# Queries, keys and values as three fp32r products of split tokens and weights

## The chip, the cores and the metric

The kernel runs on one core of a Trainium2 chip. The metric is the device time of one execution in microseconds (us). The five instruction streams of the core run side by side and meet at semaphores: TensorE (PE, with its weight loads as PEld), VectorE (DVE), ScalarE (ACT), GpSimd (POOL) and SyncE (SP), which here only issues DMAs.

## The reference

Inputs are x (32 batches, 256 tokens, 128 features), an adjacency matrix adj (256 x 256) and weights. First comes a graph network: `h = relu(adj @ (x @ Wg0 + bg0))`, then `h = relu(adj @ (h @ Wg1 + bg1))`, then four LSTMs over windows of 1 to 4 tokens, each of which overwrites the last token of its windows. Then

```python
x = _layernorm(x + gnn(x, adj, ...))
qkv = x @ W                                   # W: 128 x 384
q, k, v = ...                                 # 4 heads of 32
scores = einsum('bhid,bhjd->bhij', q, k) / sqrt(32) + mask   # -inf where adj == 0
out = einsum('bhij,bhjd->bhid', softmax(scores), v)
x = _layernorm(x + out)
```

Everything is fp32. The output has the shape of x.

## The kernel before

Stage one (graph network) handles units of 512 tokens, stage two (LSTM) units of up to 512 windows in two slots, stage three (attention) one batch of 256 tokens in each round. Products of the first two stages are made from fp32r operands: a value is split in a high part (a copy rounded to fp32r) and a low part (value minus high part), and `product3` adds hi x hi, hi x lo and lo x hi in PSUM. The attention stage uses plain fp32 matmuls and fp32 transposes against an identity. In the trace an fp32 matmul is two records, a transpose and an fp32r matmul one.

The attention stage runs rounds r = 0 to 35, written by `batch_rounds`: rounds 0 to 6 and 27 to 35 are unrolled, rounds 7 to 26 are a hardware loop of two rounds a turn. Each engine has its own list for a round and goes through it strictly in order. Batches are in flight at once: in round r, batch r has its masks and exps, batch r+1 its tokens transposed (yT) and its q, k and scores made, batch r-1 its probabilities transposed (probT) and multiplied with v (o), batch r-2 its output turned back and added, batch r+4 and r+5 their sums and layer-norm statistics.

ScalarE's list for a round: copy oT of r-2 (L1015), copy yT of r+1 (L1019), exps of head 0 (two, L998), first exp of head 1, copy of q and k of r+1 (L1027), second exp of head 1, exps of heads 2 and 3 with the probT copies of heads 2 and 3 (L1007) and the copy of v (L1036) between them. The first exp of a head waits for both of its masks.

VectorE's list: reciprocal (L1068), two masks with a minimum (L1049) for head 0, two for head 1, probT copies of heads 0 and 1 of batch r-1 (L1057), masks of heads 2 and 3, attn (L1081), the sum of tokens (L1088), statistics and moments (L1095, L1102, L1113). A mask is an instruction with an accumulator read behind it.

TensorE's list: transposes of y of r+1 (L1153), transposes of probabilities of heads 0 and 1 (L1142), q and k of r+1 (L1160, two matmuls of 256 columns), transposes of oT (L1166) and of hsum (L1174), transposes of probabilities of heads 2 and 3 (head 2 waits for VectorE's probT copy of head 0, head 3 for that of head 1), v of batch r (L1183, two matmuls of 128 columns), scores of r+1 (L1128, they wait for all eight masks of round r), o of batch r-1 (L1197).

yT, q and k, and v pass through one PSUM bank (`PSUM_QKV`) in turn. Batch 0 has its yT, q and k made ahead, in the last LSTM steps (the functions `early`), from plain fp32. Names of tiles are those of the memory they reuse: bg_adj is yT's first slot, graph_rows q and k's first slot, adjT hsum.

Of the kernel before, what the change touches and what calls it, by code (L numbers as in the profile page):

```python
# [30 lines left out]
F32 = mybir.dt.float32  # L31
F32R = mybir.dt.float32r
# [3 lines left out]
P = 128  # L36
# [11 lines left out]
def graph_kernel(nc, x, adj, Wg0, bg0, Wg1, bg1, Wih, Whh, bih, bhh, Wqkv, out):  # L48
# [17 lines left out]
    with ExitStack() as top:  # L66
# [17 lines left out]
        mask_made = sem("mask_made")  # L84
        adj_loaded = sem("adj_loaded")
        wqkv_loaded = sem("wqkv_loaded")


        adjT = sb("adjT", [P, C, T], F32)
        bg0_adj = sb("bg0_adj", [P, T], F32)  # L90
        graph_rows = sb("graph_rows", [P, 4, D], F32)
        wg0, wg1, bg0_rows, bg1_rows = (graph_rows[:, k] for k in range(4))

        hsum = adjT
        stats = sb("stats", [P, 2, 2 * C, 6], F32)
        moments = sb("moments", [P, 2, 2 * C, 2], F32)
        eps_col = sb("eps_col", [P, 1], F32)
# [2 lines left out]
        y_centred = sb("y_centred", [P, C, D], F32)  # L100
        rstd = sb("rstd", [P, 2 * C], F32)
        y_in = adj_nat[:].rearrange("p s (c d) -> p s c d", d=D)
        yT = [bg0_adj]
        qk = [graph_rows[:].rearrange("p k d -> p (k d)")]
        s_hsum = sem("s_hsum")
        s_hT = sem("s_hT")
# [27 lines left out]
        with ExitStack() as st:  # L134
            w_hi = sb("w_hi", [P, SKIPS, 2, G4], F32R, st)
            w_lo = sb("w_lo", [P, SKIPS, 2, G4], F32R, st)
            adjT_hi = sb("adjT_hi", [P, C, T], F32R, st)
            adjT_lo = sb("adjT_lo", [P, C, T], F32R, st)
            wg0_hi = sb("wg0_hi", [P, D], F32R, st)
            wg0_lo = sb("wg0_lo", [P, D], F32R, st)  # L140
            bias_nat = sb("bias_nat", [SKIPS * GATES, 2, P], F32, st)
# [286 lines left out]
            def _(act):  # L428
# [81 lines left out]
                def early(position):  # L510
                    if position == 7:
                        act.wait_ge(s_yT, 1)
                        act.wait_ge(s_y, LEAD)
                        act.activation(yT[0][:], bank[:, SPARE, 0:T], ACT.Copy).then_inc(yT_made, 1)

                lstm_steps(gates, cell_tanh, early)
                act.wait_ge(s_qk, 1)
# [3 lines left out]
            def _(dve):  # L521
# [134 lines left out]

                dve.wait_ge(wqkv_loaded, 16)
                dve.tensor_scalar(wqkv[:, 0:D], wqkv[:, 0:D], -SCALE, None, ALU.mult).then_inc(wq_scaled, 1)
                lstm_steps(cell_state, hidden_state, early)
                token_moments(3)  # L660

            @block.tensor
            def _(pe):
# [148 lines left out]
                def early(position):  # L812
                    if position == 6:
                        pe.wait_ge(y_staged[0], 16)
                        pe.wait_ge(s_y, LEAD - 1)
                        for c in range(C):
                            last = pe.transpose(bank[:, SPARE, c * P:(c + 1) * P], y_in[:, 0, c, :], ident[:])
                        last.then_inc(s_yT, 1)
                    if position in (2, 4, 6):
                        first = position - 2  # L820
                        for n in range(first, min(first + 2, LEAD)):
                            pe.wait_ge(s_hsum, n + 1)
                            wait(pe, s_y, first)
                            o = T if n == LEAD - 1 else (n - first) * T
                            for c in range(C):
                                last = pe.transpose(bank[:, SPARE, o + c * P:o + (c + 1) * P],
                                                    hsum[:, n % 2, c * P:(c + 1) * P], ident[:])
                            last.then_inc(s_hT, 1)
                    if position == 7:
                        pe.wait_ge(wq_scaled, 1)  # L830
                        pe.wait_ge(yT_made, 1)
                        pe.wait_ge(s_y, LEAD)
                        for j in range(2):
                            last = pe.matmul(bank[:, SPARE, j * T:(j + 1) * T], wqkv[:, j * D:(j + 1) * D],
                                             yT[0][:], start=True, stop=True)
                        last.then_inc(s_qk, 1)

                        pe.wait_ge(gate_done[0], gates_before(SKIPS, ITERS[SKIPS], 0))
                        for _ in range(16):
                            pe.matmul(bank[:, 0, 0:P], ident[:], ident[:], start=True, stop=True)  # L840
# [4 lines left out]
        with ExitStack() as st:  # L845
# [1 line left out]
            centred = sb("centred", [P, C, D], F32, st)  # L847
            result = sb("result", [P, 2, C, D], F32, st)

            yT.append(sb("yT1", [P, T], F32, st))  # L850
            qk.append(sb("qk1", [P, 2 * T], F32, st))
            v = sb("v", [P, 2, C, D], F32, st)
            neg_max = sb("neg_max", [P, 2, C * HEADS], F32, st)
# [17 lines left out]

            out_centred = sem("out_centred", st)

            s_v = sem("s_v", st)
            v_made = sem("v_made", st)
            s_scores = sem("s_scores", st)
# [110 lines left out]
            @block.scalar  # L987
            def _(act):

                def scores_exp(r, slot, h, c):  # L990
                    if here(r):
                        if (h, c) == (0, 0):
                            wait(act, inv_made, r - 1)
                        if c == 0:
                            act.wait_ge(max_made, (r * HEADS + h + 1) * C)
                        col = c * HEADS + h
                        p = prob[:, slot, c, h, :]
                        ins = act.activation(p, p, ACT.Exp, scale=-1.0, bias=neg_max[:, slot, col:col + 1],  # L998
                                             accum_out=prob_sum[:, slot, col:col + 1])
                        if c == C - 1:  # L1000
                            ins.then_inc(exp_done, 1)

                def probT_copy(n, h):
                    if here(n):
                        act.wait_ge(s_probT, n * 4 + h + 1)
                        wait(act, s_o, n)
                        act.activation(probT[:, h].rearrange("p c t -> p (c t)"), bank[:, PSUM_PT + h % 2, :],  # L1007
                                       ACT.Copy).then_inc(probT_act, 1)

                def batch_round(r, slot):  # L1010
                    nxt = 1 - slot
                    if here(r - 2):
                        act.wait_ge(s_o, r - 1)
                        wait(act, s_oT, r - 2)
                        act.activation(oT[:], bank[:, PSUM_O, 0:T], ACT.Copy).then_inc(oT_made, 1)  # L1015
                    if here(r + 1):
                        act.wait_ge(s_yT, r + 2)
                        wait(act, s_v, r)
                        act.activation(yT[nxt][:], bank[:, PSUM_QKV, 0:T], ACT.Copy).then_inc(yT_made, 1)  # L1019

                    scores_exp(r, slot, 0, 0)
                    scores_exp(r, slot, 0, 1)
                    scores_exp(r, slot, 1, 0)
                    if here(r + 1):
                        act.wait_ge(s_qk, r + 2)
                        wait(act, s_scores, r)
                        act.activation(qk[nxt][:], bank[:, PSUM_QKV, :], ACT.Copy).then_inc(qk_made, 1)  # L1027
                    scores_exp(r, slot, 1, 1)
                    probT_copy(r - 1, 2)
                    scores_exp(r, slot, 2, 0)  # L1030
                    probT_copy(r - 1, 3)
                    scores_exp(r, slot, 2, 1)
                    if here(r):
                        act.wait_ge(s_v, r + 1)
                        wait(act, s_o, r - 1)
                        act.activation(v[:, slot].rearrange("p c d -> p (c d)"), bank[:, PSUM_QKV, 0:C * D],  # L1036
                                       ACT.Copy).then_inc(v_made, 1)
                    scores_exp(r, slot, 3, 0)
                    scores_exp(r, slot, 3, 1)

                batch_rounds(act, batch_round)

            @block.vector
            def _(dve):
# [15 lines left out]
                def batch_round(r, slot):  # L1060
# [5 lines left out]
                    if here(r - 2):  # L1066
                        wait(dve, exp_done, (r - 1) * 4)
                        dve.reciprocal(inv_sum[:, slot], prob_sum[:, slot]).then_inc(inv_made, 1)  # L1068
                    mask_and_max(r, slot, 0)
                    mask_and_max(r, slot, 1)  # L1070
                    probT_copy(r - 1, 0)
                    probT_copy(r - 1, 1)
# [44 lines left out]

            @block.tensor
            def _(pe):
                def scores(r, slot):  # L1120
                    if here(r):
                        pe.wait_ge(qk_made, r + 1)
# [23 lines left out]
                def batch_round(r, slot):  # L1146
# [8 lines left out]
                    prob_transposes(r - 1, nxt, 0)  # L1155
                    prob_transposes(r - 1, nxt, 1)
                    if here(r + 1):
                        pe.wait_ge(yT_made, r + 2)
                        for j in range(2):
                            last = pe.matmul(bank[:, PSUM_QKV, j * T:(j + 1) * T], wqkv[:, j * D:(j + 1) * D],  # L1160
                                             yT[nxt][:], start=True, stop=True)
                        last.then_inc(s_qk, 1)
                    if here(r - 2):
                        pe.wait_ge(oT_made, r - 1)
# [14 lines left out]
                    if here(r):  # L1179
                        if here(r + 1):  # L1180
                            pe.wait_ge(qk_made, r + 2)
                        for c in range(C):
                            last = pe.matmul(bank[:, PSUM_QKV, c * D:(c + 1) * D], yT[slot][:, c * P:(c + 1) * P],  # L1183
                                             wqkv[:, 2 * D:3 * D], start=True, stop=True)
                        last.then_inc(s_v, 1)
                    scores(r + 1, nxt)
                    if here(r - 1):
# [10 lines left out]
                                                 start=(kc == 0), stop=(kc == C - 1))  # L1198
                        last.then_inc(s_o, 1)

                scores(0, 0)
                batch_rounds(pe, batch_round)

# [26 lines left out]
```

## Time and profile before

| | us |
|---|---|
| median of 3 runs | 573.48 |
| lowest, highest | 572.34, 573.98 |
| profiled execution | 572.98 |
| its span, first to last instruction | 571.2 |
| attention rounds 2 to 30, from ScalarE's oT copies | 373.19 to 552.41 |

The profiled execution is 0.5 us under the median. The mean granted clock of TensorE is 0.995 of full speed. Times in the rows are microseconds from the span's start. The third number of a group row behind the bar is the mean duration in ns. In the timeline a row is one instruction or a run of the same ones (xN), with its start, its duration, and in brackets the idle time of the engine before it and what ended that.

### The profile page before, as it was taken

The numbers are of one execution on the slowest core, as the hardware profiler recorded it, in microseconds if no ns is written. First come the engines' busy times: TensorE is split into PE (matmuls) and PEld (weight loads), VectorE is DVE, ScalarE is ACT, GpSimd is POOL, SyncE is SP. The second block draws the span as 40 slices with busy tenths as digits, with TensorE's granted clock in tenths as the row PEclk, the third lists the DMA queues.
The fourth block names the chain that finished last, engine by engine and source line by source line (L and its number), as shares of the span: only waits on it lengthen the run. The fifth ranks groups of instructions, "written<-read, shape, count | busy, mean of one in ns | idle before, by whom it ended". The sixth has DMA issues, their size and how long they took to land. (4 is left out here: it accounts for less than half of the span.)

```text
span 571.2 us, 12647 instructions
## 1 busy us (share of the span) xinstructions
PE 537.5 (94%) x3719; PEld 437.3 (77%) x3719; DVE 449.4 (79%) x1271; ACT 440.1 (77%) x1089; POOL 324.1 (57%) x376
## 2 busy tenths in 40 slices
PE   7899996988999999999999999899999999999983
PEld 7799995755777789888877777777877877777761
DVE  2567773888777877777765788799999999999982
ACT  2677775888666676675856655699999999999992
POOL 2554541466544442423422567658888888888646
PEclk9999999999999999999999999999999999999998
DMA  7900000000000000000000000001111111111101
GB/s 203 288 4 2 1 1 1 1 1 1 1 0 0 1 1 2 1 0 1 0 2 0 1 9 10 29 21 38 48 46 37 37 55 37 37 46 46 49 21 37
DMA packets 18727, 15.91 MB, mean 28 GB/s; under 512 B 1248, under 2 KB 16000, under 8 KB 18688
## 3 DMA queue, kind: packets, MB, share of 16 engines
q1 hardware_dynamic: 18048, 15.14, 8.9%
q8 instruction: 21, 0.34, 0.3%
q10 hardware_dynamic: 640, 0.28, 0.2%
q14 instruction: 18, 0.15, 0.1%
HBM read 7.03 MB, written 4.19 MB: 20 GB/s over the span
## 5 line engine op out<-in xcount | busy, mean ns | idle before, releaser
L998 ACT ACTIVATE prob<-prob,neg_max 128x256 f32<-128x256 f32 x256 | 141.8, 592 | 0.1
L500 ACT ACTIVATE gate<-bank,bias_half 128x512 f32<-128x512 f32 (+2 forms) x164 | 108.0, 673 | 11.1 <-DVE hid L621 8.3
L666 PE MATMUL bank<-h_hi,w_hi 128*128 128x512 f32 (+2 forms) x230 | 92.6, 403 | 6.8 <-ACT gate L500 4.2
L386 POOL TENSOR_TENSOR ax_lo<-hid,ax_hi 128x512 fp32r<-128x512 f32 (+2 forms) x32 | 48.1, 1503 | 87.4 <-DVE ax_hi L625 87.4
L1049 DVE CUSTOM_DVE_ANT_0 prob<-bank,masked 128x256 f32<-128x256 f32 x256 | 91.5, 414 | 3.3 <-PE bank L1128 3.3
L667 PE MATMUL bank<-h_lo,w_hi 128*128 128x512 f32 (+2 forms) x230 | 91.0, 396 | 0.0
L668 PE MATMUL bank<-h_hi,w_lo 128*128 128x512 f32 (+2 forms) x230 | 90.9, 395 | 0.0
L386 POOL TENSOR_TENSOR h_lo<-hid,h_hi 128x512 fp32r<-128x512 f32 (+2 forms) x34 | 54.1, 1592 | 62.3 <-DVE h_hi L625 62.3
L621 DVE SCALAR_TENSOR_TENSOR hid<-gate,h1b 128x512 f32<-128x512 f32 (+2 forms) x66 | 54.6, 828 | 41.5 <-ACT h1b L507 21.0
L507 ACT ACTIVATE h1b<-cell 128x512 f32<-128x512 f32 (+2 forms) x66 | 39.7, 614 | 60.0 <-DVE cell L611 47.2
L998 ACT ACTIVATION_READ_ACCUMULATOR prob<-prob,neg_max 128x1 f32 x256 | 73.1, 285 | 0.0
L1142 PE MATMUL bank<-ident,prob 128*128 128x128 f32 x512 | 67.0, 273 | 0.3
L666 PEld LDWEIGHTS bank<-h_hi,w_hi 128*128 128x128 f32 x230 | 43.3, 188 | 21.8 <-ACT gate L500 8.4
L1142 PEld LDWEIGHTS bank<-ident,prob 128*128 128x128 f32 x512 | 57.7, 141 | 2.0 <-issue 1.7
L500 ACT ACTIVATE gate<-bank,bias 128x512 f32<-128x512 f32 (+2 forms) x66 | 44.0, 667 | 10.1 <-PE bank L668 9.8
L668 PEld LDWEIGHTS bank<-h_hi,w_lo 128*128 128x128 f32 x230 | 43.4, 189 | 10.1
L666 PE MATMUL bank<-ax_hi,w_hi 128*128 128x512 f32 (+2 forms) x128 | 49.6, 387 | 1.6 <-POOL ax_lo L386 1.6
L667 PEld LDWEIGHTS bank<-h_lo,w_hi 128*128 128x128 f32 x230 | 43.4, 189 | 8.8
L667 PE MATMUL bank<-ax_lo,w_hi 128*128 128x512 f32 (+2 forms) x128 | 49.2, 385 | 0.0
L668 PE MATMUL bank<-ax_hi,w_lo 128*128 128x512 f32 (+2 forms) x128 | 49.2, 384 | 0.0
L1057 DVE COPY probT<-bank 128x512 f32<-128x512 f32 x64 | 41.1, 684 | 4.2 <-PE bank L1142 4.0
L1007 ACT ACTIVATE probT<-bank 128x512 f32<-128x512 f32 x64 | 42.9, 671 | 1.3 <-PE bank L1142 1.3
(131 smaller groups left out, 1278.5 us busy)
## 6 DMA issues: line engine op xcount, KB each, us to landing
adj_nat<-res SPq DMA_DIRECT2D x32, 128.0 KB, 2.0
out_dram<-result SPq DMA_DIRECT2D x32, 128.0 KB, 1.8
res<-in_x_dram SPq DMA_DIRECT2D x1, 512.0 KB, 7.3
adj_nat<-in_adj_dram SPq DMA_DIRECT2D x1, 256.0 KB, 3.2
res<-in_x_dram SPq DMA_DIRECT2D x1, 256.0 KB, 5.5
wqkv<-in_L_gnn_W_dram SPq DMA_DIRECT2D x1, 192.0 KB, 8.8
graph_rows<-in_L_gnn_Wg_dram ACTq DMA_DIRECT2D x2, 64.0 KB, 4.9
graph_rows<-in_L_gnn_bg_dram ACTq DMA_DIRECT2D x2, 64.0 KB, 6.1
```

The costliest lines, as they stand in the source:

```text
L386: pool.tensor_tensor(dst, full, hi.bitcast(F32), ALU.subtract).then_inc(lo_done[slot], 1)
L500: act.activation(gate[:, slot, g, w], bank[:, bank_of(p, seq, slot, g), w], ACT.Tanh, bias=b, scale=1.0 if g == 2 else 0.5).then_inc(gate_ ...
L507: act.activation(cell_t[:, slot, w], cell[:, slot, w], ACT.Tanh, scale=0.5).then_inc(tanh_done[slot], 1)
L621: dve.scalar_tensor_tensor(hid[:, slot, w], gate[:, slot, 3, w], 1.0, cell_t[:, slot, w], ALU.add, ALU.mult).then_inc(hid_done[slot], 1)
L666: pe.matmul(out_ap, lhs_hi, rhs_hi, start=start, stop=False)
L667: pe.matmul(out_ap, lhs_hi, rhs_lo, start=False, stop=False)
L668: return pe.matmul(out_ap, lhs_lo, rhs_hi, start=False, stop=stop)
L998: ins = act.activation(p, p, ACT.Exp, scale=-1.0, bias=neg_max[:, slot, col:col + 1], accum_out=prob_sum[:, slot, col:col + 1])
L1007: act.activation(probT[:, h].rearrange("p c t -> p (c t)"), bank[:, PSUM_PT + h % 2, :], ACT.Copy).then_inc(probT_act, 1)
L1049: dve.tensor_tensor_reduce(prob[:, slot, c, h, :], bank[:, h, c * T:(c + 1) * T], masked[:, c, :], 1.0, 3.0e38, ALU.add, ALU.min, neg_max[ ...
L1057: dve.tensor_copy(probT[:, h].rearrange("p c t -> p (c t)"), bank[:, PSUM_PT + h % 2, :]).then_inc(probT_dve, 1)
L1142: last = pe.transpose(bank[:, PSUM_PT + h % 2, kc * T + c * P:kc * T + (c + 1) * P], prob[:, slot, c, h, kc * P:(kc + 1) * P], ident[:])
```

## The change

Queries and keys of batches 1 to 31, and values of batches 1 to 31, are made by `product3` from split operands. The weights wqkv are split once by VectorE ahead of the LSTM steps, into the memory of adjT_hi and adjT_lo, which are free by then and now last the whole kernel. ScalarE's yT copy writes the high part (fp32r) in place of fp32. VectorE gets a new instruction in each of rounds 0 to 30, between the masks of head 0 and those of head 1: it subtracts the high part from the PSUM bank and so makes the low part (`yT_lo`). It waits for ScalarE's copy; TensorE's q and k wait for it. Batch 0 keeps plain fp32 for q, k and v.

```diff
@@ setup
+        adjT_hi = sb("adjT_hi", [P, C, T], F32R)
+        adjT_lo = sb("adjT_lo", [P, C, T], F32R)
+        wqkv_hi, wqkv_lo = (a[:].rearrange("p c t -> p (c t)")[:, 0:3 * D] for a in (adjT_hi, adjT_lo))
-        yT = [bg0_adj]
+        yT = bg0_adj
@@ vector, ahead of lstm_steps
+                dve.wait_ge(wq_scaled, 1)
+                dve.tensor_copy(wqkv_hi, wqkv[:]).then_inc(wqkv_split, 1)
+                dve.wait_ge(wqkv_split, 1)
+                dve.tensor_tensor(wqkv_lo, wqkv[:], wqkv_hi.bitcast(F32), ALU.subtract).then_inc(wqkv_split, 1)
@@ attention, scalar
-                        act.activation(yT[nxt][:], bank[:, PSUM_QKV, 0:T], ACT.Copy).then_inc(yT_made, 1)
+                        wait(act, yT_split, r)
+                        act.activation(yT_hi[:, nxt], bank[:, PSUM_QKV, 0:T], ACT.Copy).then_inc(yT_made, 1)
@@ attention, vector
                     mask_and_max(r, slot, 0)
+                    if here(r + 1):
+                        wait_apart(dve, (yT_made, r + 2))
+                        dve.tensor_tensor(yT_lo[:, nxt], bank[:, PSUM_QKV, 0:T], yT_hi[:, nxt].bitcast(F32),
+                                          ALU.subtract).then_inc(yT_split, 1)
                     mask_and_max(r, slot, 1)
@@ attention, tensor
+                def product3(out_ap, lhs_hi, lhs_lo, rhs_hi, rhs_lo):
+                    pe.matmul(out_ap, lhs_hi, rhs_hi, start=True, stop=False)
+                    pe.matmul(out_ap, lhs_hi, rhs_lo, start=False, stop=False)
+                    return pe.matmul(out_ap, lhs_lo, rhs_hi, start=False, stop=True)
-                        pe.wait_ge(yT_made, r + 2)
+                        pe.wait_ge(yT_split, r + 1)
                         for j in range(2):
-                            last = pe.matmul(bank[:, PSUM_QKV, j * T:(j + 1) * T], wqkv[:, j * D:(j + 1) * D],
-                                             yT[nxt][:], start=True, stop=True)
+                            cols = slice(j * D, (j + 1) * D)
+                            last = product3(bank[:, PSUM_QKV, j * T:(j + 1) * T], wqkv_hi[:, cols], wqkv_lo[:, cols],
+                                            yT_hi[:, nxt], yT_lo[:, nxt])
...
-                            last = pe.matmul(bank[:, PSUM_QKV, c * D:(c + 1) * D], yT[slot][:, c * P:(c + 1) * P],
-                                             wqkv[:, 2 * D:3 * D], start=True, stop=True)
+                            o = bank[:, PSUM_QKV, c * D:(c + 1) * D]
+                            chunk = slice(c * P, (c + 1) * P)
+                            if isinstance(r, int) and r == 0:
+                                last = pe.matmul(o, yT[:, chunk], wqkv[:, 2 * D:3 * D], start=True, stop=True)
+                            else:
+                                last = product3(o, yT_hi[:, slot, chunk], yT_lo[:, slot, chunk],
+                                                wqkv_hi[:, 2 * D:3 * D], wqkv_lo[:, 2 * D:3 * D])
@@ ahead of the first scores
+                pe.wait_ge(wqkv_split, 2)
```

## Rows read from the trace of the kernel before

**Rows 1.** The page: busy time, share of the span and instructions by engine.
```profile
PE 537.5 (94%) x3719; PEld 437.3 (77%) x3719; DVE 449.4 (79%) x1271; ACT 440.1 (77%) x1089; POOL 324.1 (57%) x376
```

**Rows 2.** Timeline, ScalarE's oT copies: start, duration, engine, line, what, shapes, count.
```profile
373.19 0.38 ACT L1015 ACTIVATE oT<-bank 128x256 f32<-128x256 f32 x1
...
552.41 0.47 ACT L1015 ACTIVATE oT<-bank 128x256 f32<-128x256 f32 x1
```

**Rows 3.** Timeline of VectorE over two rounds of the attention stage.
```profile
508.66 0.20 DVE L1068 RECIPROCAL inv_sum<-prob_sum 128x8 f32<-128x8 f32 x1
...
515.08 0.20 DVE L1068 RECIPROCAL inv_sum<-prob_sum 128x8 f32<-128x8 f32 x1 [0.39 <-issue]
...
515.84 0.42 DVE L1049 CUSTOM_DVE_ANT_0 prob<-bank,masked 128x256 f32<-128x256 f32 x1
...
516.53 1.28 DVE L1057 COPY probT<-bank 128x512 f32<-128x512 f32 x2
...
518.76 0.42 DVE L1049 CUSTOM_DVE_ANT_0 prob<-bank,masked 128x256 f32<-128x256 f32 x1
...
519.11 0.42 DVE L1081 TENSOR_TENSOR attn<-bank,inv_sum 128x256 f32<-128x256 f32 x1
...
519.44 0.41 DVE L1088 SCALAR_TENSOR_TENSOR res<-bank,res 128x256 f32 x1
...
521.08 0.20 DVE L1068 RECIPROCAL inv_sum<-prob_sum 128x8 f32<-128x8 f32 x1
...
521.85 0.42 DVE L1049 CUSTOM_DVE_ANT_0 prob<-bank,masked 128x256 f32<-128x256 f32 x1
```

**Rows 4.** Timeline of ScalarE and TensorE in the same round.
```profile
516.96 0.50 ACT L998 ACTIVATE prob<-prob,neg_max 128x256 f32<-128x256 f32 x1
...
519.24 1.15 PE L1128 MATMUL bank<-graph_rows 32*128 32x256 f32 x16 [0.27 <-DVE neg_max L1049]
...
520.32 1.07 PE L1197 MATMUL bank<-probT,v 128*32 128x256 f32 x16
...
521.32 0.44 PE L1153 MATMUL bank<-ident,adj_nat 128*128 128x128 f32 x2
...
521.61 0.38 ACT L1015 ACTIVATE oT<-bank 128x256 f32<-128x256 f32 x1
...
521.87 0.38 ACT L1019 ACTIVATE yT<-bank 128x256 f32<-128x256 f32 x1
```

**Rows 5.** Timeline, starts that waited: an LSTM step and attention round 0.
```profile
101.02 0.62 ACT L507 ACTIVATE h1b<-cell 128x512 f32<-128x512 f32 x1
...
101.74 0.69 DVE L621 SCALAR_TENSOR_TENSOR hid<-gate,h1b 128x512 f32<-128x512 f32 x1 [0.62 <-ACT h1b L507]
...
361.66 0.44 PE L1153 MATMUL bank<-ident,adj_nat 128*128 128x128 f32 x2
...
362.13 0.38 ACT L1019 ACTIVATE yT<-bank 128x256 f32<-128x256 f32 x1 [4.49 <-PE bank L1153]
```

**Rows 6.** Timeline of TensorE: fp32r products, graph stage; fp32 ones, attention.
```profile
67.16 0.29 PE L667 MATMUL bank<-adjT_lo,x_hi 128*128 128x256 f32 x1
...
68.36 0.29 PE L668 MATMUL bank<-adjT_hi,x_lo 128*128 128x256 f32 x1
...
448.06 1.13 PE L1160 MATMUL bank<-yT,wqkv 128*128 128x256 f32 x4
449.03 0.38 PE L1166 MATMUL bank<-ident,oT 128*128 128x128 f32 x2
...
449.47 1.04 PE L1142 MATMUL bank<-ident,prob 128*128 128x128 f32 x8
450.34 0.61 PE L1183 MATMUL bank<-wqkv,bg_adj 128*128 128x128 f32 x4
450.88 1.15 PE L1128 MATMUL bank<-qk 32*128 32x256 f32 x16
```

**Rows 7.** Timeline of VectorE, the first LSTM step.
```profile
98.27 0.69 DVE L600 SCALAR_TENSOR_TENSOR cell<-gate 128x512 f32<-128x512 f32 x1 [2.68 <-ACT gate L500]
```

## What I predict, and why

> **What bounds the kernel now.** I read the busy shares first: over the whole span TensorE (PE) is the busiest, with VectorE (DVE) and ScalarE (ACT) behind it [rows 1]. The reader could stop there and call it a TensorE kernel. But the edited code runs in the attention stage, so I read that stage on the timeline, batch round by batch round. From round 2 to round 31, ScalarE's copy of oT starts at 373.19 and 552.41 us [rows 2]: 29 rounds in 179.22 us, 6.18 us each.
>
> Which engine sets 6.18? ScalarE's round has no gap: from the third exp of a round (516.96) to the next oT copy (521.61) it issues back to back [rows 4]. VectorE starts its reciprocal at 508.66, 515.08 and 521.08 [rows 3]: 6.42 and 6.00 us, and the only idle time is 0.39 at 515.08, "issue", which is the loop's turn once in two rounds. So VectorE works 6.0 us in a round plus 0.4 in every second one, mean 6.21, and ScalarE needs about 6.16. TensorE is not ahead of either: its scores at 519.24 waited 0.27 for VectorE's neg_max [rows 4]. Three engines are within 0.1 us of each other; VectorE has nothing spare in the loop.
>
> **The change, part by part.**
>
> *Split of the weights.* Two VectorE instructions over 384 columns, once, ahead of the LSTM steps. VectorE's next work there, at 98.27, follows 2.68 us of idle time [rows 7]. A 256-column tensor_tensor lasts 0.42 [rows 3]; 1.5 times that, twice, with two waits on itself, is an estimate of 1.3 to 1.5 us. It fits under the 2.68, which is ended by a ScalarE gate. Cost 0; without that cover 1.5 us, once. TensorE's wait for the split before the first scores comes some 260 us later: 0.
>
> *Scalar copy.* The yT copy keeps its shape and writes fp32r instead of fp32: 0. Its new wait for the low part of the batch before is met a round earlier: 0. Range of both, -0.1 to +0.1 us a round.
>
> *The low part on VectorE.* One tensor_tensor, PSUM source, 128x256, in rounds 0 to 30: 31 of them. The nearest row is the attn instruction, same kind, source and size: it lasts 0.42, and the next instruction starts 0.33 after it (519.11 to 519.44) [rows 3]. I take 0.34. By itself that makes VectorE's rounds 6.34 and 6.76. The Trainium skill (VectorE: DVE Perf Modes, "The DRAIN you can't avoid") says that the next operation doesn't start until the pipe is empty; by that the new instruction would cost its full 0.42 and the sum would be 31 x 0.08 = 2.5 us higher. The spacing of 0.33 behind a duration of 0.42 speaks against it here.
>
> *The new wait.* This is the larger term. The low part sits behind the two masks of head 0 and ahead of head 1's, and needs ScalarE's yT copy of the same round. VectorE reaches that place at 521.85 in the round shown [rows 3], while yT's copy starts at 521.87 and lasts 0.38 [rows 4]: 0.4 to 0.5 us too late, and VectorE was behind ScalarE by nearly all it can be there. Queued behind the waiting instruction are six masks, two probT copies, attn, the sum, the moments. For the last masks TensorE's scores wait, and behind them stand the value product with the probabilities and the next transposes of y, for which ScalarE's next yT copy waits. So a closed ring arises that before did not exist: yT copy, low part, masks, scores, o, y transposes, yT copy. Its length, link by link:
>
> - yT copy 0.38, and 0.10 from a ScalarE end to a waiting VectorE start (101.02 + 0.62 to 101.74) [rows 5]: 0.48
> - low part 0.34
> - first mask of head 1 to last mask of head 3, with both probT copies between: 515.84 to 518.76 [rows 3], 2.92
> - last mask to scores, a start that really waited: 518.76 to 519.24, 0.48 [rows 3, 4]
> - scores to o: 519.24 to 520.32, 1.08; o to y transposes: to 521.32, 1.00 [rows 4]
> - y transposes to yT copy, where the copy waited: 361.66 to 362.13, 0.47 [rows 5]
>
> Sum 6.77 us. ScalarE's oT copy does not lengthen it: o's matmuls last 1.07, the copy follows, and yT comes 0.26 behind it (521.61 to 521.87), 1.4 from o's start against 1.47 by the transposes. Two shorter rings lie beside it. ScalarE alone: yT copy and latency 0.48, low part 0.34, two masks with latency about 0.82, then from the third exp to the next oT 4.65 and 0.26 to yT: 6.55. VectorE alone: 6.34 and 6.76. The longest rules: 6.77, within a hair of VectorE's loop rounds.
>
> *TensorE.* An fp32 product of 256 columns is two records; both together (four records) run from 448.06 to 449.03, 0.97 [rows 6]. Fp32r products of 256 columns start 0.12 apart (67.16 to 68.36, ten) [rows 6]; six are 0.72, with the same 0.10 of first weight load 0.82: 0.15 less. It starts later, as it waits for the low part (about 0.35 to 0.45 later in the round), and is done before ScalarE wants it (the third exp moves too). The v product has 128 columns: four records from 450.34 to 450.88, 0.54. Fp32r of 128 columns stands in no row. Below: half of 0.12 each, 0.36 for six. Above: no better than a whole fp32 product of 128 columns, about 0.22 each, 1.3. I take 0.11 to 0.12 each, 0.7, as fp32 records of 128 columns start 0.11 apart (eight from 449.47 to 450.34) and fp32r ones of twice the width hardly further, so width isn't what sets that pace. Ahead of v stand head 3's transposes, which wait for VectorE's second probT copy. Counted from the round's oT copy: low part 0.75, second probT copy done 3.0, head 3's four transposes 3.1 to 3.5, v to 4.3; scores could go at 4.4, and the masks let them go at 4.5. Cost 0, with 0.1 us to spare. That is thin.
>
> **Sum.** Rounds 2 to 30: 29 x 6.77 = 196.3, against 179.2: +17.1. Round 0: the copy of yT waits for TensorE until 362.13 [rows 5], so the low part starts at about 362.6 and ScalarE's third exp is 0.15 late; the rest hides. Round 1: about +0.5 by the same ring. From round 31 on there is no low part: 0. Together +17.7. The profiled execution took 573.0 (span 571.2), 0.5 below the median of 573.5: **590.7 us, +3.1%.** The ring's links are read to 0.05 each, so 6.66 to 6.87 a round: 587 to 594.
>
> **Rivals.**
>
> *A. The v product in fp32r is slow (17%).* If 128 columns cost 0.22 each, v ends 0.6 later, 0.5 behind the masks, and the ring goes through TensorE: 7.25 us a round, 15 us more: 605. For it: no row shows so narrow an fp32r product. Against: fp32 records of the same width at 0.11.
>
> *B. Only VectorE's own time counts (9%).* If ScalarE runs far enough ahead that yT is copied when VectorE arrives, the price is 0.34 x 20 loop rounds, 6.8, and (6.34 - 6.18) x 9 others, 1.4: 581. Against it: ScalarE's yT copy itself hangs on TensorE's transposes behind o, so it can't run ahead.
>
> *C. The ring through TensorE is shorter than read, ScalarE's is left (8%).* 6.55 to 6.6 a round, with VectorE's 6.76 in the loop's turns: about 584 to 587.
>
> *D. TensorE is the bound and gets lighter (4%).* The busy share [rows 1] speaks for it. The q,k products give 0.15 back; v, at 0.06 a product, up to 0.54 - 0.36 = 0.18 more: at best 0.33 x 31 = 10 us, 563. It decides from the point where VectorE has more than 0.34 us free in each round and yT is there in time; the rows give it 0.2 on average. The Trainium skill (FP8 and Floating Point Precision, section "TensorE Precision Notes") counts true fp32 as four passes through the array, so three products would be three quarters of it; that would give 0.25 x (0.86 + 0.45) = 0.33 a round, an estimate. This trace shows fp32r products of 256 columns at 0.12 each, three of them 0.36, against 0.43 for the fp32 one (0.97 less the first weight load, halved) [rows 6]: a sixth saved, not a quarter.
>
> *E. No difference (2%).* All is hidden: 573.
>
> **How the numbers follow.** Forecast 60%, A 17%, B 9%, C 8%, D 4%, E 2%. The range 582 to 605 takes in the forecast, C and nearly all of A. A kernel whose runs lie within 0.3% of each other can tell 1.7 us from nothing: faster 0.04, same 0.03, slower 0.93.
>
> **What would show it.** Right: oT copies of ScalarE 6.7 to 6.8 us apart; VectorE idle 0.2 to 0.5 before the low part, released by ScalarE's yT; ScalarE idle before its third exp or its yT copy; scores released by neg_max; q,k records 0.12 apart. v's products 0.11 to 0.12 apart, and about 0.22 apart if A. Wrong: no idle time before the low part (B), or scores that start straight behind v (A). VectorE's split must lie ahead of 98.27 with the LSTM's first gates unmoved.

## The result, and the profile after

The changed kernel takes 592.9 us (median of 6 runs, 592.3 to 595.0) against 573.6 us (6 runs): ratio 1.0344, 95% interval 1.0329 to 1.0358. Slower by 19.3 us; forecast were 17.7. The busy shares on the page hardly tell that anything happened; TensorE is at 93% where it was at 94% [rows 1]:

```profile
PE 552.0 (93%) x3843; PEld 443.3 (75%) x3843; DVE 460.2 (78%) x1304; ACT 449.9 (76%) x1089; POOL 324.0 (55%) x376
```

The timeline does. ScalarE's oT copies of rounds 2 and 31, which answer to [rows 2]:

```profile
376.47 0.38 ACT L1024 ACTIVATE oT<-bank 128x256 f32<-128x256 f32 x1
...
574.41 0.38 ACT L1024 ACTIVATE oT<-bank 128x256 f32<-128x256 f32 x1
```

The 29 rounds between take 197.94 us, 6.83 each, against 179.22 and 6.18: +18.7. From the second copy to the end of the span it is 18.7 us, as before (18.8). Ahead of round 2 the profiled execution is 3.3 us later. Of that 2.5 had come about before the first scores (360.58 us before, 363.07 after). This execution, 594.95 us, is the slowest of the six, and in its first 125 us TensorE's granted clock is a little lower:

```profile
0.00:60.00 60.00, 53.98 (x387) 50.23 (x388) 32.76 (x46) 36.10 (x54) 26.66 (x28) 0.97 0.43 118
60.00:125.00 65.00, 57.92 (x344) 48.61 (x342) 45.21 (x64) 47.04 (x74) 27.41 (x20) 0.97 0.00 1
```

(Busy times of PE, PEld, DVE, ACT, POOL in a stretch, granted clock, DMA share, GB/s; both stretches of the kernel before have 1.00.) The change does nothing in these 125 us but the split of the weights, and the traces of the experiments show that the split isn't the cause of the 2.5 us. With 0.97 in the first stretch and 1.00 in the second, a kernel with the split reaches its first scores at 361.17 us ("The products without the instruction") and one without it at 361.32 ("Longer turns of the loop"). With 1.00 in both stretches the first scores come at 360.4 to 360.6, with one stretch at 0.97 at 361.2 to 362.1, with both at 363.07, in this execution alone. So 3.3 less 2.5 leaves 0.8 for rounds 0 and 1 (13.40 us from the first scores to round 2's oT copy, 12.61 before), and 18.7 + 0.8 is 19.5, beside 19.3 of the medians.

One round of the changed kernel, in order of time, with the ring that was forecast; it answers to [rows 3, 4]:

```profile
499.66 0.39 ACT L1029 ACTIVATE yT_hi<-bank 128x256 fp32r<-128x256 f32 x1
...
500.15 0.42 DVE L1082 TENSOR_TENSOR yT_lo<-bank,yT_hi 128x256 fp32r<-128x256 f32 x1 [0.42 <-ACT yT_hi L1029]
...
500.49 0.41 DVE L1059 CUSTOM_DVE_ANT_0 prob<-bank,masked 128x256 f32<-128x256 f32 x1
...
500.63 0.39 PE L1135 MATMUL bank<-yT_hi,adjT_hi 128*128 128x256 f32 x1
...
501.29 0.51 ACT L1007 ACTIVATE prob<-prob,neg_max 128x256 f32<-128x256 f32 x1 [0.27 <-DVE neg_max L1059]
...
501.44 0.38 PE L1186 MATMUL bank<-ident,oT 128*128 128x128 f32 x2
...
502.93 0.30 PE L1135 MATMUL bank<-adjT_hi,yT_hi 128*128 128x128 f32 x1
...
503.40 0.42 DVE L1059 CUSTOM_DVE_ANT_0 prob<-bank,masked 128x256 f32<-128x256 f32 x1
...
503.51 0.28 PE L1137 MATMUL bank<-adjT_hi,yT_lo 128*128 128x128 f32 x1
...
503.88 0.74 PEld L1147 LDWEIGHTS bank<-qk 32*128 32x128 f32 x16 [0.24 <-DVE neg_max L1059]
503.89 1.15 PE L1147 MATMUL bank<-qk 32*128 32x256 f32 x16
...
504.96 1.07 PE L1222 MATMUL bank<-probT,v 128*32 128x256 f32 x16
...
505.96 0.44 PE L1172 MATMUL bank<-ident,adj_nat 128*128 128x128 f32 x2
...
506.57 0.38 ACT L1029 ACTIVATE yT_hi<-bank 128x256 fp32r<-128x256 f32 x1
...
506.99 0.42 DVE L1082 TENSOR_TENSOR yT_lo<-bank,yT_hi 128x256 fp32r<-128x256 f32 x1
...
513.28 0.39 ACT L1029 ACTIVATE yT_hi<-bank 128x256 fp32r<-128x256 f32 x1
```

Read the bracket of the low part (L1082): VectorE sat idle 0.42 us until ScalarE's copy was there. The masks of head 1 start 0.34 behind it, ScalarE's third exp then waits 0.27 for their neg_max, and the scores' weight load waits 0.24 for the last neg_max. The whole ring lasts 499.66 to 506.57, 6.91 us, in this round. The next, which ends at 513.28, takes 6.71, so a pair has 6.81 each. In that next round the low part has hardly any idle time before it: VectorE has just stood still for 0.40 at the loop's turn, which comes once in two rounds, and reaches the wait that much later. In rounds 2 to 30 outside the loop, which have no turn, it is idle 0.34 to 0.99. The list of waits between 400 and 540 us, some 20 rounds, has the wait for yT 11 times; its rows are engine, tile, line, whom it waited for, us in total, times, longest:

```profile
PEld bank L1135 <- DVE yT_lo L1082: 8.0, 20, 0.4
DVE yT_lo L1082 <- ACT yT_hi L1029: 4.7, 11, 0.5
PEld bank L1147 <- DVE neg_max L1059: 4.5, 19, 0.2
```

### The profile page after: what moved, and what is told of

It is laid out like the page before. It is cut to its first block and busy times, and to the rows that moved or that the text cites. A ratio compares the mean times of both kernels' runs of the same rounds, so it can differ in the third digit from the quotient of the medians.

```text
span 593.1 us, 12960 instructions
## 1 busy us (share of the span) xinstructions
PE 552.0 (93%) x3843; PEld 443.3 (75%) x3843; DVE 460.2 (78%) x1304; ACT 449.9 (76%) x1089; POOL 324.0 (55%) x376
## 5 line engine op out<-in xcount | busy, mean ns | idle before, releaser
L1007 ACT ACTIVATE prob<-prob,neg_max 128x256 f32<-128x256 f32 x256 | 128.1, 503 | 6.5 <-DVE neg_max L1059 5.6
L1059 DVE CUSTOM_DVE_ANT_0 prob<-bank,masked 128x256 f32<-128x256 f32 x256 | 93.6, 413 | 3.1 <-PE bank L1147 3.1
L1161 PE MATMUL bank<-ident,prob 128*128 128x128 f32 x512 | 73.0, 278 | 1.3 <-DVE probT L1067 0.9
L1161 PEld LDWEIGHTS bank<-ident,prob 128*128 128x128 f32 x512 | 55.7, 141 | 12.4 <-issue 5.7
L674 PEld LDWEIGHTS bank<-h_hi,w_lo 128*128 128x128 f32 x230 | 43.7, 190 | 10.1
L1007 ACT ACTIVATION_READ_ACCUMULATOR prob<-prob,neg_max 128x1 f32 x256 | 49.4, 193 | 0.0
L992 POOL TENSOR_TENSOR res<-res,attn 128x256 f32 (+1 forms) x32 | 23.3, 729 | 42.7 <-DVE attn L1095 42.7
L359 POOL TENSOR_TENSOR x_lo<-res,x_hi 128x512 fp32r<-128x512 f32 x16 | 20.7, 1294 | 40.4 <-ACT x_hi L447 40.4
```

The source lines that it names most:

```text
L359: pool.tensor_tensor(x_lo[:, slot], res[:, bass.ds(n * BU * C, BU * C), :], x_hi[:, slot].bitcast(F32), ALU.subtract).then_inc(s_xl, 1)
L674: return pe.matmul(out_ap, lhs_lo, rhs_hi, start=False, stop=stop)
L992: pool.tensor_tensor(tokens_of(n), tokens_of(n), attn[:, slot], ALU.add).then_inc(sum_made, 1)
L1059: dve.tensor_tensor_reduce(prob[:, slot, c, h, :], bank[:, h, c * T:(c + 1) * T], masked[:, c, :], 1.0, 3.0e38, ALU.add, ALU.min, neg_max[ ...
L1161: last = pe.transpose(bank[:, PSUM_PT + h % 2, kc * T + c * P:kc * T + (c + 1) * P], prob[:, slot, c, h, kc * P:(kc + 1) * P], ident[:])
```

## The experiments

The theory is the ring of the prediction: what costs is where the wait stands in VectorE's list, not the work added. The rivals: TensorE's three products, the instruction itself, or a price that doesn't depend on the place.

### One place: the low part behind the masks of head 1

```diff
                     mask_and_max(r, slot, 0)
-                    if here(r + 1): (low part)
                     mask_and_max(r, slot, 1)
+                    if here(r + 1): (low part)
```

> The changed kernel with the low part moved behind the masks of head 1 on VectorE, nothing else. Ring theory (yT copy, low part, masks, scores, o, y transposes, yT copy): two masks (0.69 us) leave the ring, 6.8 to 6.1 a round, so it no longer decides; VectorE's own 6.34 and 6.76 remain: 581 to 584 us, with no idle time before the low part. Rival, the instruction and TensorE's products cost what they cost wherever the low part stands: 593, unchanged.

Measured: 586.3 us, ratio 1.0213 (1.0188 to 1.0239). Two thirds of a microsecond out of the ring bring back 6.6 us. The forecast of 581 to 584 was too low, for two reasons. The first lies in the rounds: 2 to 30 take 189.3 us, 10.1 more than before, where VectorE's own 6.34 and 6.76 would make it 8.8. The rounds outside the loop take 6.42 us, and so does every second one in it:

```profile
495.45 0.39 ACT L1029 ACTIVATE yT_hi<-bank 128x256 fp32r<-128x256 f32 x1
495.95 0.42 DVE L1083 TENSOR_TENSOR yT_lo<-bank,yT_hi 128x256 fp32r<-128x256 f32 x1
...
496.43 0.39 PE L1135 MATMUL bank<-yT_hi,adjT_hi 128*128 128x256 f32 x1 [0.19 <-DVE yT_lo L1083]
...
497.44 0.60 ACT L1037 ACTIVATE qk<-bank 128x512 f32<-128x512 f32 x1
```

From yT copy to q,k copy it is 1.99 us: copy, low part, six products. ScalarE's own list, three exps between the two copies, needs 1.74 (0.27 for its copy and 3 x 0.49). So ScalarE loses 0.25 in such a round, 6.16 becomes 6.42. This is a third ring, yT copy to q,k copy, which I had left out. The other rounds of the loop take 6.75, which is VectorE's own work with the loop's turn; no idle time stands before their low part.

The second reason, larger in the traced execution, lies in rounds 0 and 1. From the first scores to round 2's oT copy this traced execution needs 15.66 us, against 12.61 in the kernel before and 13.40 in the changed one. From 366 to 373 us the granted clock was 0.51, the lower of TensorE's two levels (1.2 GHz), and the scores' matmuls last 2.09 there in place of 1.15. Just before, TensorE had stood 1.54 for the low part and 0.47 for ScalarE's copy of q and k:

```profile
364.92 0.39 PE L1135 MATMUL bank<-yT_hi,adjT_hi 128*128 128x256 f32 x1 [1.54 <-DVE yT_lo L1083]
...
366.59 1.23 PE L1206 MATMUL bank<-wqkv,bg_adj 128*128 128x128 f32 x4 [0.47 <-ACT qk L1037]
367.75 2.09 PE L1147 MATMUL bank<-qk 32*128 32x256 f32 x16
```

Whether the other executions of this kernel had the lower clock there is not known.

### One place too late: behind both probT copies

```diff
                     probT_copy(r - 1, 1)
+                    if here(r + 1): (low part)
```

> The changed kernel with the low part moved behind both probT copies, so one place later still. Ring theory: the wait for yT is met long before, but another ring closes: low part 0.47, q and k 0.82, two small pairs of transposes 0.44, head 2 and 3 transposes 0.87, v 0.7, scores 1.4, then reciprocal, four masks and two probT copies 2.7: 7.4 a round, about 609 us. Rival, later is better since no engine waits for ScalarE any more: 581 to 584 as behind head 1. Rival, position is indifferent: 593.

Measured: 615.2 us, ratio 1.073 (1.0699 to 1.0761); 7.51 us a round in the loop, 7.29 behind it, against 7.4 and 609 us expected. Rounds 0 and 1, which the expectation left out, take 3.5 us more than before, with a granted clock of 0.60 from 366 to 370 us. The same instruction, the same waits, now met early by VectorE, and the kernel is 22 us slower than with the instruction four starts earlier. The wait has gone to the others:

```profile
496.94 0.20 DVE L1078 RECIPROCAL inv_sum<-prob_sum 128x8 f32<-128x8 f32 x1 [0.67 <-ACT prob L1007]
...
499.75 0.41 DVE L1085 TENSOR_TENSOR yT_lo<-bank,yT_hi 128x256 fp32r<-128x256 f32 x1
...
500.22 0.39 PE L1135 MATMUL bank<-yT_hi,adjT_hi 128*128 128x256 f32 x1 [1.27 <-DVE yT_lo L1085]
...
501.24 0.60 ACT L1037 ACTIVATE qk<-bank 128x512 f32<-128x512 f32 x1 [1.22 <-PE bank L1137]
...
502.27 0.31 PE L1135 MATMUL bank<-adjT_hi,yT_hi 128*128 128x128 f32 x1
...
503.06 1.15 PE L1147 MATMUL bank<-qk 32*128 32x256 f32 x16
...
504.45 0.20 DVE L1078 RECIPROCAL inv_sum<-prob_sum 128x8 f32<-128x8 f32 x1 [0.77 <-ACT prob L1007]
```

TensorE stands 1.27 for the low part, ScalarE 1.22 for q and k, and VectorE 0.77 at its reciprocal. From reciprocal to low part 2.81, to q,k 0.47, to v 2.05, to scores 0.79, to the next reciprocal 1.39: 7.51, the ring as expected, its links within about 0.1 each. (The list names ScalarE's exp as the reciprocal's releaser. But the exps that it waits for are those of batch r-2, done a round before; the reciprocal stands behind the wait for the scores as well, and it is the scores that had just ended. Where the engine named had long been done, it was another.)

### One place earlier: ahead of the masks of head 0

```diff
+                    if here(r + 1): (low part)
                     mask_and_max(r, slot, 0)
-                    if here(r + 1): (low part)
```

> The changed kernel with the low part one place earlier, ahead of the masks of head 0. Ring theory: two more masks stand in the ring, 0.69 a round more, 7.5 a round, some 30 rounds: 612 to 614 us, and VectorE idle for over 1 us before the low part. Rival, position is indifferent: 593. Rival, earlier is better, since q and k can start earlier: under 590.

Measured: 616.4 us, ratio 1.0753 (1.0733 to 1.0774), 7.53 us a round in the loop against 6.81. Two more masks in the ring, +0.72 a round. The time is 2.4 us above the forecast's 614, and 2.6 of the rise over the kernel before lie in rounds 0 and 1, which the expectation did not count. VectorE's idle time before the low part is over 1 us, as forecast, in one round of a pair (1.14) and outside the loop (up to 1.67); in the other round it is 0.64, behind 0.40 of the loop's turn:

```profile
498.59 0.42 DVE L1081 TENSOR_TENSOR yT_lo<-bank,yT_hi 128x256 fp32r<-128x256 f32 x1 [1.14 <-ACT yT_hi L1029]
...
505.28 0.20 DVE L1078 RECIPROCAL inv_sum<-prob_sum 128x8 f32<-128x8 f32 x1 [0.40 <-issue]
...
506.12 0.42 DVE L1081 TENSOR_TENSOR yT_lo<-bank,yT_hi 128x256 fp32r<-128x256 f32 x1 [0.64 <-ACT yT_hi L1029]
```

Four places of one instruction give 616, 593, 586 and 615 us. Its own work is the same in all.

### The instruction without the wait

```diff
-                        wait_apart(dve, (yT_made, r + 2))
-                        dve.tensor_tensor(yT_lo[:, nxt], bank[:, PSUM_QKV, 0:T], yT_hi[:, nxt].bitcast(F32), ...)
+                        dve.tensor_tensor(yT_lo[:, nxt], bank[:, 0, 0:T], masked[:, 0, :], ...)
```

Beside this edit TensorE's wait goes back to ScalarE's yT copy, ScalarE's added wait goes, and the products take the high part of the tokens where they took the low one. So this kernel leaves out the low part of the tokens and does not make the full products.

> The changed kernel with an instruction of the same kind and size in the low part's place that reads scores and mask instead of yT and so waits for nothing; TensorE waits for the yT copy as before, and takes the high part of the tokens in place of the low part. Same products, same instructions, no wait. Ring theory: VectorE's own 0.34 per round is left, 581 to 584 us. Rival, TensorE's products: 593. Rival, VectorE's instruction is dearer than 0.34: above 586.

Measured: 583.4 us, ratio 1.0174 (1.015 to 1.0199): the instruction's work without its wait costs 9.5 us, the wait 9.5 more. VectorE's reciprocals, to be read beside [rows 3]:

```profile
497.77 0.20 DVE L1077 RECIPROCAL inv_sum<-prob_sum 128x8 f32<-128x8 f32 x1 [0.40 <-ACT prob L1007]
504.21 0.20 DVE L1077 RECIPROCAL inv_sum<-prob_sum 128x8 f32<-128x8 f32 x1
510.96 0.20 DVE L1077 RECIPROCAL inv_sum<-prob_sum 128x8 f32<-128x8 f32 x1 [0.40 <-ACT prob L1007]
```

13.19 us for two rounds, 12.42 in the kernel before: 0.38 a round where I had 0.34. In the list itself the instruction takes its 0.34 (498.54 to 498.88); the rest is a wait of about 0.1 ahead of one reciprocal in two. (Both 0.40 are the loop's turn, as the 0.39 of [rows 3], though the list names an exp.) In the written-out rounds 3 to 6 of this kernel the oT copies are still 6.16 apart. The instruction is not hidden for good there: the reciprocals are 6.27 to 6.51 apart, so VectorE falls behind ScalarE until the loop, where its rounds decide.

### The products without the instruction

```diff
-                    if here(r + 1): (low part on VectorE, and both waits for it)
-                                            yT_hi[:, nxt], yT_lo[:, nxt])
+                                            yT_hi[:, nxt], yT_hi[:, nxt])
```

This kernel too leaves out the low part of the tokens and does not make the full products.

> The changed kernel without the low part on VectorE: three products, with the high part of the tokens in place of the low one. Ring theory: VectorE bounds as before, TensorE's changes hide: 573 to 574.5 us, ratio 0.999 to 1.002. Rival, TensorE counts: 10 us less if q, k and v got lighter, 580 or more if v's 128-column products are dear.

Measured: 574.7 us, ratio 1.0015 (0.9999 to 1.0031). TensorE runs twelve fp32r products of a round in place of eight fp32 records, and the time moves by 0.9 us or not at all. In the trace rounds 2 to 30 take 179.22 us, the same as in the kernel before. The TensorE rivals fall, in both directions.

### The instruction and the waits with plain fp32 products

```diff
+            yT_hi = sb("yT_hi", [P, 2, T], F32, st)
-                            last = product3(... wqkv_hi, wqkv_lo, yT_hi[:, nxt], yT_lo[:, nxt])
+                            last = pe.matmul(... wqkv[:, j * D:(j + 1) * D], yT_hi[:, nxt], start=True, stop=True)
```

The low part is still made, but nothing reads it.

> The changed kernel with the low part and both waits kept, but q, k and v as plain fp32 products of an fp32 yT. Ring theory: TensorE is not in the ring except for scores, o and transposes, whose cost is the same: 592 to 594 us, as the changed kernel. Rival, TensorE's three products are what costs: 574 to 582.

Measured: 593.8 us, ratio 1.036 (1.034 to 1.0381), the changed kernel's time without its products; rounds 2 to 30 take 197.94 us in both traces. With the run above this is the cleanest pair of the study: all of the cost comes with VectorE's instruction and the waits around it.

### The wait nearly alone, on the kernel before

```diff
+                    if here(r + 1):
+                        wait_apart(dve, (yT_made, r + 2))
+                        dve.tensor_tensor(tiny[:], yT[nxt][:, 0:8], yT[nxt][:, 8:16], ALU.subtract)
```

> The kernel before, with one tiny VectorE instruction (8 columns, in SBUF) between the masks of head 0 and head 1 that waits for ScalarE's yT copy; its output is used by nobody. The wait nearly alone. Ring theory: the measured 6.8 a round less 0.34 for the low part plus about 0.1 for the tiny one, 6.55 to 6.6: 29 x 0.4, 584 to 586 us. Rival, the price is the instruction's own work: 574 to 576.

Measured: 586.3 us, ratio 1.023 (1.0211 to 1.0249). An instruction over 8 columns costs 13 us, since it waits:

```profile
505.83 0.17 DVE L1073 TENSOR_TENSOR tiny<-yT 128x8 f32<-128x8 f32 x1 [0.42 <-ACT yT L1020]
```

The idle time of 0.42 is that of the changed kernel, its rounds in the loop 6.52 us. The forecast of 584 to 586 was met within 0.3 us. These 13 us and the 9.5 of the instruction without its wait make more than the 19.3 of both together: the two prices don't add, since in each kernel another chain of waits is the longest. (Nor is the tiny instruction always tiny: in the last three rounds that have it, it lasts 0.42 to 0.49 us, and those rounds are as long as the changed kernel's.)

### ScalarE's added wait

```diff
-                        wait(act, yT_split, r)
```

> The changed kernel without ScalarE's wait for the low part of the batch before, which follows from its wait for v. In the changed kernel's loop the yT copy starts 0.39 behind the oT copy in every second round against 0.26 before, with register arithmetic and a semaphore wait of ScalarE's queue between. If that is the added wait: 10 to 20 rounds times 0.1, 591 to 592 us. If it is not: 593.

Measured: 593.8 us, ratio 1.036 (1.0334 to 1.0386). No gain in the time: the second case of the expectation. In its trace the link from y transposes to yT copy in every second round is 0.55 where it was 0.61, and rounds 2 to 30 take 197.39 us in place of 197.94. That half microsecond, from one trace each, would be the wait's price, too little to see in the times. (In rounds 0 and 1 this traced execution is 1.0 us longer than the changed kernel's, with a granted clock of 0.60 from 366 to 370 us.)

### Longer turns of the loop, on the kernel before

```diff
-                with eng.Fori(0, (LOOP_TO - LOOP_FROM) // 2) as it:
-                    batch_round(it * 2 + LOOP_FROM, 1)
-                    batch_round(it * 2 + LOOP_FROM + 1, 0)
+                with eng.Fori(0, (LOOP_TO - LOOP_FROM) // 4) as it:
+                    for k in range(4):
+                        batch_round(it * 4 + LOOP_FROM + k, (LOOP_FROM + k) % 2)
```

> The kernel before with the attention loop written as five turns of four rounds in place of ten of two, nothing else. In the kernel before VectorE alone needs 6.0 us a round and 0.4 for each turn of the loop, mean 6.21; with half the turns 6.11, so that ScalarE's 6.16 decides. If VectorE's turns bound the kernel before: 573.5 less 20 x 0.04 = 0.8 us, 572.7 us, and oT copies 6.16 apart through the loop. Rival: ScalarE bounds it anyway, 573.5.

Measured: 573.9 us, ratio 1.0002 (0.9986 to 1.0018). VectorE is no longer first: behind the last mask of head 1 it waits for TensorE's transposes, 0.56 us to the probT copy where it is 0.34 without a wait.

```profile
472.56 0.42 DVE L1049 CUSTOM_DVE_ANT_0 prob<-bank,masked 128x256 f32<-128x256 f32 x1
473.12 1.29 DVE L1057 COPY probT<-bank 128x512 f32<-128x512 f32 x2
```

But ScalarE's oT copies are 6.17 apart through the loop where they were 6.19, not the 6.16 of the forecast, and rounds 2 to 30 take 0.24 us less, not 0.8. The kernel before shows why there was so little to have. VectorE's rounds, 6.21 on average, are only 0.03 longer than ScalarE's first rounds in the loop, and it starts with a lead that it loses bit by bit. From the last mask to the scores it is 0.80 us in the round below and 0.63 in the one before it. From 457 us on it is 0.48, the spacing of a start that waits, in one round of a pair, and from 482 us on in both:

```profile
425.35 0.42 DVE L1049 CUSTOM_DVE_ANT_0 prob<-bank,masked 128x256 f32<-128x256 f32 x1
...
426.15 1.15 PE L1128 MATMUL bank<-qk 32*128 32x256 f32 x16
```

(The first line is VectorE's, the second TensorE's; beside them [rows 3, 4], where it is 0.48.) So the round of [rows 3, 4] stands for the later part of the loop. No version was found that beats the kernel before.

## Why the prediction was right, and where it missed

*The split of the weights* was forecast to cost nothing, under 2.68 us of idle time [rows 7]. The two instructions take 0.96 us from the first's start to the second's end, less than the 1.3 to 1.5 estimated, and idle time is left behind them:

```profile
96.88 0.36 DVE L662 CAST adjT_hi<-wqkv 128x384 fp32r<-128x384 f32 x1
97.28 0.56 DVE L664 TENSOR_TENSOR adjT_lo<-wqkv,adjT_hi 128x384 fp32r<-128x384 f32 x1
100.75 0.69 DVE L602 SCALAR_TENSOR_TENSOR cell<-gate 128x512 f32<-128x512 f32 x1 [2.92 <-ACT gate L502]
```

Part of these 2.92 is this execution's lower clock, 0.83 between 90 and 100 us. In the run with plain fp32 products, at full clock there, 1.69 is left, and from the scaling of the weights to this first cell state it is 3.04 us where the kernel before has 3.05. So the cost is 0, as forecast.

*The low part.* In the ring its link is 0.34 (500.15 to 500.49), as read from attn [rows 3], and not its full duration of 0.42. The section of the Trainium skill that the prediction weighs there (VectorE: DVE Perf Modes, "The DRAIN you can't avoid") also says that a next operation that is not held starts earlier, a held one being one that waits for all earlier ones to finish; the spacing of 0.34 agrees with that. Without its wait the low part costs 0.38 a round.

*The ring.* The mechanism is the one forecast; the sum was short. Forecast 6.77 us a round, measured 6.83 on average: 6.81 in the loop and 6.87 in the written-out rounds. Link by link in the round shown: yT copy and latency 0.49 (forecast 0.48), low part 0.34 (0.34), masks and probT copies 2.91 (2.92), last mask to scores 0.49 (0.48), scores to o 1.07 (1.08), o to transposes 1.00 (1.00), transposes to yT copy 0.61 (0.47). The last is the term that missed, in every second round of the loop; in the others it is 0.47. Where it is 0.61, ScalarE's oT copy starts 1.22 behind o where it is 1.14 otherwise, and yT follows it by 0.39 instead of 0.34. I had let the transposes alone decide and said that oT does not lengthen the ring; in these rounds it does. ScalarE's added wait, which the prediction put at 0, explains 0.06 of it (the experiment on it). The rest falls on the loop's turn, one round in two, but was not taken apart. The first link gives some of it back: in the round that follows it is 0.42 (506.57 to 506.99), so that a pair takes 6.91 and 6.71.

In the written-out rounds another link missed: last mask to scores is 0.57, not 0.48. There the scores don't start any sooner with v done:

```profile
394.29 0.42 DVE L1059 CUSTOM_DVE_ANT_0 prob<-bank,masked 128x256 f32<-128x256 f32 x1
...
394.46 0.28 PE L1137 MATMUL bank<-adjT_hi,yT_lo 128*128 128x128 f32 x1
394.86 1.15 PE L1147 MATMUL bank<-qk 32*128 32x256 f32 x16
```

(The first line is VectorE's, the others TensorE's.) v's last product starts 0.40 before the scores, in the loop 0.38. But v is not what holds them: with plain fp32 products v is done 0.30 before the scores start, against 0.12 here, and the link is 0.57 to 0.58 as well. The prediction took a link of the loop, 0.48, for rounds outside it; where the 0.09 comes from stays open. Both misses together are the 1.6 us by which the forecast for these rounds (196.3) was short of 197.9; the forecast for rounds 0 and 1 was 0.6, measured 0.8. The forecast of 590.7 adds 17.7 to the profiled execution's 573.0; added to the median of 573.5 it would be 591.2.

*What the prediction said would show it.* ScalarE's oT copies are 6.76 and 6.85 apart in the loop (forecast 6.7 to 6.8), and the scores wait for neg_max. The idle time before the low part, forecast at 0.2 to 0.5, is 0.42 in one round of two, near nothing in the other, and 0.34 to 0.99 outside the loop. That VectorE has nothing spare was read late in the loop ("Longer turns of the loop"); in its first rounds the scores don't wait for VectorE.

*TensorE.* The six q,k products last 0.81 with the first weight load (500.63 to 501.44), forecast 0.82. The products of 128 columns, for which no row stood, start 0.10 to 0.14 apart (six starts from 502.93 to 503.51), as chosen, not 0.22: rival A fell. The pair of experiments on the products shows that none of this reaches the time, so rival D fell too. At 256 columns three products take 0.36 against 0.43 for the fp32 one; at 128 columns three take 0.35 and the two fp32 records 0.22, by their spacing of 0.11. The Trainium skill (FP8 and Floating Point Precision, "TensorE Precision Notes") counts four passes for true fp32; that three products are then three quarters of it is the prediction's estimate, and this trace has five sixths at 256 columns and no saving at 128.

*Rivals B and C.* B, VectorE's own work alone, was priced at 581; without the wait the kernel takes 583.4, so VectorE's work alone gives half of the rise, and B's price was 2 low. C, ScalarE's ring alone, 584 to 587, was not it, since scores waited for neg_max; but once the low part stands behind head 1 a ScalarE ring of 6.42 appears that I had not drawn.

## What to carry to other kernels

Where the engines are as near to each other as here (6.16 and 6.21 us a round), price an added instruction by the closed ring that its wait makes, not by its duration: follow the wait through everything queued behind it until it comes back to itself, and add the links. Then try the place: the same instruction cost 12 to 43 us in four places of one list, and the best was the one where what it waits for is just there and TensorE, which uses it, waits little (0.19 us). Lighter q and k products on TensorE, 94% busy by the page, were worth nothing here, since it was another engine's wait that closed the ring.

## What I had not expected of the hardware

Halving the loop's turns took VectorE out of the first place and left the time unchanged, since ScalarE stood 0.05 us a round behind it. The same instructions ran in their first 125 us at a granted clock of 0.97 or 1.00, which goes with about 2.5 us of 595 in the profile of the changed kernel, more than the 1.6 us by which the ring was misread; why the clock differs between executions is open. And in one traced execution ("One place: the low part behind the masks of head 1") the granted clock was 0.51 for 7 us, after TensorE had waited 1.54 us and 0.47 more soon after; no forecast here had counted that. Waits of 1.00 and 0.61 us in the same two places went with 0.60 from 366 to 370 us in the run without ScalarE's added wait, and with 1.00 in the changed kernel, so the waits alone don't tell whether it comes.
